# Retention scores from each head's own 32 rows on four row strips, instead of zero-masked 128-row keys

## The chip, the cores and the metric

One core of one Trainium2 chip runs the whole program. The metric is the device time of one execution in microseconds, as the median of several runs. The engines of the core are TensorE (PE, its weight loads PEld), VectorE (DVE), ScalarE (ACT), GpSimd (POOL) and SyncE (SP), which start the DMA transfers. They run side by side and wait for each other through semaphores.

## The reference: what is computed

The program is a decoder of two layer groups on x of 8 x 256 x 128: retention, a depooling cross layer, experts, then a convolution layer, cross attention, experts. The change touches the first of them, retention, with four heads of 32 query/key and 64 value columns. In the kernel's terms it computes, for each batch row of 256 positions and each head h:

```
xn        = layernorm(x)
q, k      = rotary(xn Wq), rotary(xn Wk)        (decay factors folded into the rotary tables)
v, gate   = xn Wv, silu(xn Wg)
scores_h  = k_h q_h^T, lower triangle kept      (contraction over the 32 rows of head h)
o_h       = scores_h v_h, rms-normalised, times gate times gain
x         = x + o Wo
```

All of it is float32.

## The kernel before

**Tiling and stages.** x lies in on-chip memory as 16 tiles of 128 tokens. `retention_layer` works through them in four rounds (`turns(..., PAIRS, body)`), each of four tiles, which are two batch rows of 256 tokens. Each engine has its own instruction stream with its order written out by hand. The streams meet at semaphores, and TensorE writes into eight banks of accumulator memory that are reused within a round (line 393).

**A round on TensorE** (lines 423 to 466). It waits for the rotated q and k (L425) and for all of v and gate (L426). Then it makes the scores: for each of the two batch rows s and four heads h one matmul for keys 0 to 127 against all 256 queries (L434) and one for keys 128 to 255 against the later 128 queries (L435), both into one bank of its own for (s, h). The keys come from `kT_head`, which holds for each head all 128 rows of kT with the rows of the other three heads set to zero, so that a contraction over 128 rows gives one head's scores. For s = 1 it first waits until the previous round's result has been added to x (L429), since the banks 5, 6, 7 and 0 are free only then. Then come the value matmuls of s = 0, behind four masked scores (L439), and of s = 1, behind eight (L445 to L447: 24 matmuls). Their outputs go to banks 1 and 6, which are also scores banks. Behind them the next round's projections are issued (`project`: transposes L338, q/k L413, v/gate L418), then the transposes of the gated output (L456, seen as L338), and the output projection (L464).

**A round on the other engines.** ScalarE squares the value outputs (L499), copies the transposed input and v and gate (L476, L483, L484), copies the transposed output (L506), and then runs `part_k` (L486 to L491): once kT is there, four activations over 128x512, each copying kT with a per-row scale of one or zero into one head's part of `kT_head`. TensorE waits for them one by one in s = 0 (L432). VectorE begins a round with the addition of the round before (L570), normalises the next tiles (L191, called in L542), and then multiplies each of the eight scores banks by the causal mask (L546). Later come a sum of squares, an inverse root in small steps, the scaling of the output (L563) and the rotary products of the next round (L530). GpSimd multiplies the output by the gain (L600), adds up q and k of the next round (L588), and prepares the next gain (L596).

Round 0 differs in that no addition precedes it and its tiles are normalised early. Round 3 has no next tiles to normalise and no projections to make. After round 3 a block ends, and the depool layer starts with its own streams.

A float32 matmul shows as two records of TensorE and two weight loads in the trace.

Of the kernel before, what the change touches and what calls it, by code (L numbers as in the profile page):

```python
# [8 lines left out]
ACT = mybir.ActivationFunctionType  # L9
# [6 lines left out]
P = 128  # L16
B, S, D = 8, 256, 128
# [4 lines left out]
WIDE = PAIR * P  # L22
# [4 lines left out]
RH, RQK, RV = 4, 32, 64  # L27
CAUSAL = 384
# [54 lines left out]
def turns(engine, n, body):  # L83

    body(0, True)
    with engine.Fori(1, n - 1) as i:
        body(i, True)
    body(n - 1, False)
# [37 lines left out]
def wait_last_round(engine, sem, value):  # L126

    if not isinstance(value, int) or value > 0:
        engine.wait_ge(sem, value)
# [205 lines left out]
def transpose_tiles(pe, bank, tiles, ident, n=PAIR):  # L335

    for j in range(n):
        ins = pe.transpose(bank[:, j * P:(j + 1) * P], tiles(j), ident)  # L338
    return ins


def retention_layer(core):

    nc, arg, x, ident, bank = core.nc, core.arg, core.x, core.ident, core.bank
    with ExitStack() as ctx:
        def sb(name, shape, dt=F32):
            return core.sb(ctx, "ret_" + name, shape, dt)

        def sem(name):
            return core.layer_sem("ret_" + name)  # L350
# [5 lines left out]
        rot = sb("rot", [P, 4, WIDE])  # L356
        qT = sb("qT", [P, WIDE])
        kT = sb("kT", [P, WIDE])
        kT_head = sb("kT_head", [P, RH, WIDE])
        v = sb("v", [P, PAIR, RH * RV])  # L360
        gate = sb("gate", [P, PAIR, RH * RV])
        gain = sb("gain", [P, PAIR, RH * RV])
# [11 lines left out]
        qk_ready = sem("qk_ready")  # L374
        rot_ready = sem("rot_ready")
        qk_rotated = sem("qk_rotated")
        k_parted = sem("k_parted")
        vg_ready = sem("vg_ready")
        vg_read = sem("vg_read")
        gain_ready = sem("gain_ready")  # L380
        scores_ready = sem("scores_ready")
# [11 lines left out]
        SCORES, QK, VG, O = ((1, 2, 3, 4), (6, 7, 0, 5)), (2, 3, 4, 7), (5, 0, 2, 3), (1, 6)  # L393
# [3 lines left out]
        @block.sync  # L397
        def _(sp):
            for layer in LOAD_ORDER:
                for buffer, source in core.loads[layer]:  # L400
                    sp.dma_start(buffer, source).then_inc(core.loaded[layer], 16)

        @block.tensor
        def _(pe):
            core.wait_loaded(pe, "ret")

            def project(i):

                pe.wait_ge(xn_ready, 4 * i + 4)
                transpose_tiles(pe, bank[0], lambda j: xn[:, j, :], ident[:, :]).then_inc(xn_turned, 1)  # L410
                pe.wait_ge(xnT_ready, i + 1)
                for a in range(4):
                    pe.matmul(bank[QK[a]][:, :], wqk[:, a, :], xnT[:, :], start=True, stop=True).then_inc(qk_ready, 1)  # L413
                for j in range(PAIR):
                    if j >= 2:

                        pe.wait_ge(rot_ready, 4 * i + j - 1)
                    pe.matmul(bank[VG[j]][:, :], xnT[:, j * P:(j + 1) * P], wvg[:, :],  # L418
                              start=True, stop=True).then_inc(vg_ready, 1)

            project(0)

            def body(i, more):

                pe.wait_ge(qk_rotated, 2 * i + 2)  # L425
                pe.wait_ge(vg_read, 8 * i + 8)  # L426
                for s in range(2):
                    if s == 1:
                        wait_last_round(pe, y_added, i)  # L429
                    for h in range(RH):  # L430
                        if s == 0:
                            pe.wait_ge(k_parted, 4 * i + h + 1)  # L432
                        at, bk = s * S, bank[SCORES[s][h]]
                        pe.matmul(bk[:, 0:S], kT_head[:, h, at:at + P], qT[:, at:at + S], start=True, stop=True)  # L434
                        pe.matmul(bk[:, S:CAUSAL], kT_head[:, h, at + P:at + S], qT[:, at + P:at + S],  # L435
                                  start=True, stop=True).then_inc(scores_ready, 1)

                for s in range(2):
                    pe.wait_ge(scores_masked, 8 * i + 4 * s + 4)  # L439
                    bk = bank[O[s]]  # L440
                    for h in range(RH):
                        vh = slice(h * RV, (h + 1) * RV)
                        out0 = bk[:, h * RV:(h + 1) * RV]
                        out1 = bk[:, S + h * RV:S + (h + 1) * RV]
                        pe.matmul(out0, scores[:, s, h, 0:P], v[:, 2 * s, vh], start=True, stop=True)  # L445
                        pe.matmul(out1, scores[:, s, h, P:S], v[:, 2 * s, vh], start=True, stop=False)
                        mm = pe.matmul(out1, scores[:, s, h, S:CAUSAL], v[:, 2 * s + 1, vh], start=False, stop=True)  # L447
                    mm.then_inc(o_ready, 1)
                if more:
                    project(i + 1)  # L450

                    pe.wait_ge(rot_ready, 4 * i + 8)

                pe.wait_ge(o_gated, i + 1)
                for a in range(2):
                    transpose_tiles(pe, bank[OT[a]], lambda j: o[:, j, a * P:(a + 1) * P],  # L456
                                    ident[:, :]).then_inc(o_turned, 1)
                if more:

                    pe.wait_ge(vg_read, 8 * i + 10)  # L460
                pe.wait_ge(oT_ready, 2 * i + 2)
                for j in range(PAIR):
                    for a in range(2):
                        mm = pe.matmul(bank[Y][:, j * P:(j + 1) * P], oT[:, a, j * P:(j + 1) * P], wo[:, a, :],  # L464
                                       start=(a == 0), stop=(a == 1))
                mm.then_inc(y_ready, 1)
            turns(pe, PAIRS, body)

        @block.scalar
        def _(act):  # L470
            core.wait_loaded(act, "ret")
            act.preload_act_table(ACT.Silu)

            def copy_projections(i):
                act.wait_ge(xn_turned, i + 1)
                act.activation(xnT[:, :], bank[0][:, :], ACT.Copy).then_inc(xnT_ready, 1)  # L476
                for j in range(PAIR):
                    act.wait_ge(vg_ready, 4 * i + j + 1)
                    bk = bank[VG[j]]
                    if j == 0:  # L480

                        wait_last_round(act, gain_ready, i)
                    act.activation(v[:, j, :], bk[:, 0:RH * RV], ACT.Copy).then_inc(vg_read, 1)  # L483
                    act.activation(gate[:, j, :], bk[:, RH * RV:], ACT.Silu).then_inc(vg_read, 1)  # L484

            def part_k(i):  # L486

                wait_last_round(act, scores_ready, 8 * i)
                act.wait_ge(qk_rotated, 2 * i + 2)
                for h in range(RH):  # L490
                    act.activation(kT_head[:, h, :], kT[:, :], ACT.Copy, scale=core.head_rows[:, h:h + 1]).then_inc(k_parted, 1)  # L491

            copy_projections(0)
            part_k(0)

            def body(i, more):
                for s in range(2):
                    act.wait_ge(o_ready, 2 * i + s + 1)
                    act.activation(osq[:, 2 * s:2 * s + 2, :],  # L499
                                   bank[O[s]][:, :].rearrange("p (j n) -> p j n", j=2),  # L500
                                   ACT.Square).then_inc(osq_ready, 1)
                if more:
                    copy_projections(i + 1)
                for a in range(2):
                    act.wait_ge(o_turned, 2 * i + a + 1)
                    act.activation(oT[:, a, :], bank[OT[a]][:, :], ACT.Copy).then_inc(oT_ready, 1)  # L506
                if more:
                    part_k(i + 1)
            turns(act, PAIRS, body)

        @block.vector
# [1480 lines left out]
def store_x(core, out):  # L1992

    with ExitStack() as ctx:
# [4 lines left out]
        def _(sp):  # L1999
            sp.dma_start(out.rearrange("(t p) d -> p t d", p=P), core.x[:, :, :]).then_inc(stored, 16)  # L2000
            sp.wait_ge(stored, 16)


LAYERS = [retention_layer, depool_layer, first_expert_layer, conv_layer, cross_attention_layer,
          second_expert_layer]

# [151 lines left out]
```

## Time and profile before

| | |
|---|---|
| median of 3 runs | 895.11 us (890.87 to 895.16) |
| profiled execution, first to last instruction (span) | 886.0 us |
| retention layer in it | up to about 122.3 us |
| TensorE busy over the span | 71% |
| VectorE, ScalarE, GpSimd busy | 51%, 28%, 27% |
| mean granted TensorE clock | 0.813 |

For the profiled execution the span is the time at hand; no total is given beside it. The median of the runs stands 9.1 us above it, and the lowest run 4.9 us above it. How to read it: the shares of busy time are averages over six layers with different limits, and only the first 122 us are touched by the change, so it is the timeline of those that has to be followed. A timeline row has start, length, engine, line, operation and operands, a count where rows are merged, and in brackets how long the engine sat idle before and who released it. Records of one engine may overlap, so the distance of starts tells the pace and the length tells the latency.

### The profile page before, as it was taken

What the parts mean: (1) busy time and instruction counts of PE and PEld (TensorE: products, weight loads), DVE (VectorE), ACT (ScalarE), POOL (GpSimd) and SP (SyncE); (2) the same over time, 40 slices, a digit from 0 to 9 for tenths busy, and PEclk for the clock granted to TensorE, in tenths of its full rate; (3) what the DMA queues carried; (4) which work ended last, traced back from release to release, by engine and by line L of the source; (5) the groups of instructions that cost most, each with busy time, mean ns of one, the idle gap of its engine ahead of it and who ended that gap; (6) DMA issues with size and microseconds to landing.
All of it is one profiled execution on the core that took longest, in us unless ns stands there. A gap on an engine that the chain in (4) does not pass through costs nothing. (4 is left out here: it accounts for less than half of the span.)

```text
span 886.0 us, 12367 instructions
## 1 busy us (share of the span) xinstructions
PE 629.5 (71%) x3316; PEld 486.6 (55%) x3317; DVE 451.9 (51%) x1168; ACT 250.2 (28%) x491; POOL 243.5 (27%) x350
## 2 busy tenths in 40 slices
PE   3999724589430888237727999999973746999990
PEld 1677624478320777226625868686852423666660
DVE  4555529762761333365365364655536653555554
ACT  0333343010211555100002433324222204555540
POOL 0133316211076577302150000000000671444441
PEclk9999955555555999759878999999985557999996
DMA  9940000000112222400000000000001121111115
GB/s 323 307 199 0 1 1 0 1 0 1 66 51 72 64 71 71 120 0 1 0 24 24 1 24 2 24 0 1 0 1 66 48 63 38 42 42 42 42 30 151
DMA packets 43498, 44.55 MB, mean 50 GB/s; under 512 B 7949, under 2 KB 38031, under 8 KB 42735
## 3 DMA queue, kind: packets, MB, share of 16 engines
q1 hardware_dynamic: 33543, 32.15, 11.6%
q0 software_dynamic: 4544, 9.35, 3.2%
q10 hardware_dynamic: 5376, 2.63, 1.1%
q8 instruction: 17, 0.28, 0.1%
q14 instruction: 18, 0.15, 0.1%
HBM read 31.73 MB, written 12.37 MB: 50 GB/s over the span
## 5 line engine op out<-in xcount | busy, mean ns | idle before, releaser
L1964 POOL DMA_INDIRECT outputs<-ffn_y,ffn_to_row x78 | 76.7, 984 | 29.2 <-POOL ffn_waited L1963 13.7
L1910 DVE TENSOR_TENSOR ffn_h<-ffn_clipped,psum 128x176 f32<-128x176 f32 (+1 forms) x78 | 40.0, 512 | 76.4 <-ACT ffn_clipped L1750 26.5
L1946 POOL DMA_INDIRECT slot_rows<-ffn_xn_all,ffn_slot_i x64 | 62.6, 978 | 58.6 <-ACT ffn_xn_all L1722 39.8
L1686 PE MATMUL psum<-ffn_down,ffn_hT 128*128 (+1 forms) x468 | 65.6, 276 | 1.2 <-DVE ffn_y L1917 1.1
L1348 ACT ACTIVATE xat_prob<-psum 128x512 f32<-128x512 f32 x64 | 38.2, 597 | 90.9 <-PE psum L1295 90.9
L1670 PE MATMUL psum<-ffn_up,ffn_rowT 128*128 x156 | 62.0, 480 | 0.0
L1936 POOL COPY ffn_xn_all<-ffn_output_rows 128x32 uint32<-128x32 uint32 x2 | 0.5, 241 | 218.8 <-remote 200.3
L1686 PEld LDWEIGHTS psum<-ffn_down,ffn_hT 128*128 128x128 f32 (+1 forms) x468 | 58.3, 191 | 2.1 <-issue 2.0
L1672 PE MATMUL psum<-ffn_up,ffn_rowT 128*128 x156 | 59.4, 463 | 0.0
L1664 PE MATMUL psum<-ret_ident,ffn_row 128*128 128x128 f32 x78 | 23.1, 296 | 49.0 <-DMA ffn_row<-slot_rows 47.8
L1417 DVE RECIPROCAL xat_updT<-psum 128x512 f32<-128x512 f32 x8 | 26.9, 3356 | 60.4 <-PE psum L1254 60.1
L1274 PE MATMUL psum<-xat_kT_head,xat_qT 128*128 128x256 f32 x256 | 56.0, 379 | 0.8 <-DVE xat_qT L1379 0.8
L1295 PE MATMUL psum<-xat_qT_less,xat_kT_head 128*128 128x256 f32 x256 | 55.9, 379 | 0.0
L1274 PEld LDWEIGHTS psum<-xat_kT_head,xat_qT 128*128 128x128 f32 x256 | 48.3, 190 | 8.1 <-DVE xat_qT L1379 1.7
L1295 PEld LDWEIGHTS psum<-xat_qT_less,xat_kT_head 128*128 128x128 f32 x256 | 48.3, 190 | 6.4
L1400 DVE TENSOR_REDUCE xat_top<-psum 128x4 f32<-128x1024 f32 x32 | 39.2, 1226 | 18.2 <-PE psum L1274 18.2
L1904 DVE TENSOR_SCALAR ffn_clipped<-psum 128x512 f32<-128x512 f32 x39 | 27.0, 691 | 31.6 <-PE psum L1670 31.6
L1760 ACT ACTIVATE ffn_hT<-psum 88x256 f32<-88x256 f32 (+1 forms) x78 | 38.1, 489 | 10.4 <-PE psum L1679 9.4
L1679 PEld LDWEIGHTS psum<-ret_ident,ffn_h 128*128 128x128 f32 (+1 forms) x234 | 28.9, 135 | 21.6 <-issue 20.1
L1664 PEld LDWEIGHTS psum<-ret_ident,ffn_row 128*128 128x128 f32 x78 | 11.5, 147 | 52.9 <-issue 49.7
L1672 PEld LDWEIGHTS psum<-ffn_up,ffn_rowT 128*128 128x128 f32 x156 | 28.9, 196 | 19.2 <-issue 19.2
L1679 PE MATMUL psum<-ret_ident,ffn_h 128*128 128x128 f32 (+1 forms) x234 | 38.5, 274 | 0.1
(316 smaller groups left out, 1288.3 us busy)
## 6 DMA issues: line engine op xcount, KB each, us to landing
ffn_row<-slot_rows SPq DMA_DIRECT2D x78, 64.5 KB, 1.8
ffn_up<-in_ffn_up SPq DMA_DIRECT2D x1, 4096.0 KB, 13.1
dep_ctx<-in_ctx SPq DMA_DIRECT2D x1, 2048.0 KB
ffn_down<-in_ffn_down SPq DMA_DIRECT2D x1, 2048.0 KB, 16.6
ffn_got<-outputs SPq DMA_DIRECT2D x8, 256.0 KB, 5.7
ffn_got<-outputs ACTq DMA_DIRECT2D x8, 256.0 KB, 6.3
xat_ctxT<-in_ctxT SPq DMA_DIRECT2D x4, 512.0 KB, 3.7
ffn_blank<-in_blank SPq DMA_DIRECT2D x2, 967.5 KB, 4.7
```

The lines of the kernel that those rows point to most:

```text
L1274: mm = pe.matmul(psum[:, (6, 0)[c] + h % 2, g * S:(g + 1) * S], qT[:, g, j * P:(j + 1) * P], kT_head[:, h, g, at:at + S], start=True, stop ...
L1295: mm = pe.matmul(bank[RING[n % 4]][:, t * S:(t + 1) * S], kT_head[:, h % 4, g, at + t * P:at + (t + 1) * P], qT_less[:, g, at:at + S], sta ...
L1348: act.activation(prob[:, s, h, :, :], bank[RING[n % 4]].rearrange("p (a t) -> p a t", a=2), ACT.Exp, scale=XD ** -0.5).then_inc(probs_read ...
L1400: vec.tensor_reduce(top[:, j, :, MAX_ROW + 2 * c * HEAD_ROWS:MAX_ROW + (2 * c + 1) * HEAD_ROWS + 1:HEAD_ROWS] .rearrange("p g h -> p h g") ...
L1670: pe.matmul(bank[GATE[s]][:, 0:width], rowT[:, s, :], w["up"][:, bass.ds(at, width)], start=True, stop=True).then_inc(gate_ready, 1)
L1672: pe.matmul(bank[UP[s]][:, 0:width], rowT[:, s, :], w["up"][:, bass.ds(at + width, width)], start=True, stop=True).then_inc(up_ready, 1)
L1679: mm = pe.transpose(bank[HT][0:chunk, c * P:(c + 1) * P], h[:, s, c * chunk:(c + 1) * chunk], ident[:, :])
L1686: mm = pe.matmul(bank[OUT][:, 0:D], hT[:, s, c * P:(c + 1) * P], w["down"][:, bass.ds(at + c * D, D)], start=(c == 0), stop=(c == chunks - 1))
L1760: act.activation(hT[:, s, :], bank[HT][0:chunk, 0:chunks * P], ACT.Copy).then_inc(hT_ready, 1)
L1910: vec.tensor_tensor(h[:, s, :], clipped[:, s, 0:width], bank[UP[s]][:, 0:width], ALU.mult).then_inc(h_ready, 1)
L1946: pool.indirect_dma_start(out=rows_d, out_offset=bass.IndirectOffsetOnAxis(ap=slot_i[:, k, t:t + 1], axis=0), in_=xn_all[:, k, t, :], in_o ...
L1964: pool.indirect_dma_start(out=outputs_d, out_offset=bass.IndirectOffsetOnAxis(ap=to_row[:, lane:lane + 1], axis=0), in_=y[:, lane, :], in_ ...
```

## The change

The buffer `kT_head`, the semaphore `k_parted`, the waits for it and the sixteen activations of `part_k` are removed. TensorE reads each head's own 32 rows directly from kT and qT, so each scores matmul contracts over 32 rows, at row offset 0, 32, 64 or 96. In each s the four matmuls of 256 columns are now issued head by head first, and then the four of 128 columns; the semaphore for a head's scores is still raised by its second matmul. The number and the shapes of the outputs, the banks and all other waits stay.

```diff
--- before.py
+++ after.py
@@ -356,7 +356,6 @@
         rot = sb("rot", [P, 4, WIDE])
         qT = sb("qT", [P, WIDE])
         kT = sb("kT", [P, WIDE])
-        kT_head = sb("kT_head", [P, RH, WIDE])
         v = sb("v", [P, PAIR, RH * RV])
         gate = sb("gate", [P, PAIR, RH * RV])
         gain = sb("gain", [P, PAIR, RH * RV])
@@ -374,7 +373,6 @@
         qk_ready = sem("qk_ready")
         rot_ready = sem("rot_ready")
         qk_rotated = sem("qk_rotated")
-        k_parted = sem("k_parted")
         vg_ready = sem("vg_ready")
         vg_read = sem("vg_read")
         gain_ready = sem("gain_ready")
@@ -427,12 +425,14 @@
                 for s in range(2):
                     if s == 1:
                         wait_last_round(pe, y_added, i)
+                    at = s * S
                     for h in range(RH):
-                        if s == 0:
-                            pe.wait_ge(k_parted, 4 * i + h + 1)
-                        at, bk = s * S, bank[SCORES[s][h]]
-                        pe.matmul(bk[:, 0:S], kT_head[:, h, at:at + P], qT[:, at:at + S], start=True, stop=True)
-                        pe.matmul(bk[:, S:CAUSAL], kT_head[:, h, at + P:at + S], qT[:, at + P:at + S],
+                        rows = slice(h * RQK, (h + 1) * RQK)
+                        pe.matmul(bank[SCORES[s][h]][:, 0:S], kT[rows, at:at + P], qT[rows, at:at + S],
+                                  start=True, stop=True)
+                    for h in range(RH):
+                        rows = slice(h * RQK, (h + 1) * RQK)
+                        pe.matmul(bank[SCORES[s][h]][:, S:CAUSAL], kT[rows, at + P:at + S], qT[rows, at + P:at + S],
                                   start=True, stop=True).then_inc(scores_ready, 1)
 
                 for s in range(2):
@@ -483,15 +483,7 @@
                     act.activation(v[:, j, :], bk[:, 0:RH * RV], ACT.Copy).then_inc(vg_read, 1)
                     act.activation(gate[:, j, :], bk[:, RH * RV:], ACT.Silu).then_inc(vg_read, 1)
 
-            def part_k(i):
-
-                wait_last_round(act, scores_ready, 8 * i)
-                act.wait_ge(qk_rotated, 2 * i + 2)
-                for h in range(RH):
-                    act.activation(kT_head[:, h, :], kT[:, :], ACT.Copy, scale=core.head_rows[:, h:h + 1]).then_inc(k_parted, 1)
-
             copy_projections(0)
-            part_k(0)
 
             def body(i, more):
                 for s in range(2):
@@ -504,8 +496,6 @@
                 for a in range(2):
                     act.wait_ge(o_turned, 2 * i + a + 1)
                     act.activation(oT[:, a, :], bank[OT[a]][:, :], ACT.Copy).then_inc(oT_ready, 1)
-                if more:
-                    part_k(i + 1)
             turns(act, PAIRS, body)
 
         @block.vector
```

## Rows read from the trace of the kernel before

**Rows 1.** The page's first line and the granted TensorE clock in 40 slices.

```profile
span 886.0 us, 12367 instructions
...
PEclk9999955555555999759878999999985557999996
```

**Rows 2.** Timeline of VectorE: start us, length us, engine, line, operation, count [idle before <-releaser].

```profile
28.76 5.14 DVE L546 TENSOR_TENSOR ret_scores<-psum,ret_causal 128x384 f32<-128x384 f32 x8 [3.10 <-PE psum L435]
...
52.01 1.12 DVE L191 TENSOR_SCALAR ret_xn<-x_x,ret_ln_mean,ret_ln_r 128x128 f32 x4 [0.39 <-DVE x_x L570]
53.04 3.80 DVE L546 TENSOR_TENSOR ret_scores<-psum,ret_causal 128x384 f32<-128x384 f32 x8
...
75.92 3.80 DVE L546 TENSOR_TENSOR ret_scores<-psum,ret_causal 128x384 f32<-128x384 f32 x8
...
97.33 4.94 DVE L546 TENSOR_TENSOR ret_scores<-psum,ret_causal 128x384 f32<-128x384 f32 x8
```

**Rows 3.** Group of the masks, 0 to 140 us: count | busy us, mean ns | idle before.

```profile
L546 DVE TENSOR_TENSOR ret_scores<-psum,ret_causal 128x384 f32<-128x384 f32 x32 | 16.4, 552 | 4.4 <-PE psum L435 3.1
```

**Rows 4.** Timeline of TensorE's matmuls, 27 to 102 us.

```profile
27.83 0.67 PE L434 MATMUL psum<-ret_qT,ret_kT_head 128*128 128x256 f32 x2 [1.45 <-ACT ret_kT_head L491]
...
28.56 0.60 PE L434 MATMUL psum<-ret_qT,ret_kT_head 128*128 128x256 f32 x2
28.99 0.38 PE L435 MATMUL psum<-ret_qT,ret_kT_head 128*128 128x128 f32 x2
...
33.14 0.33 PE L445 MATMUL psum<-ret_v,ret_scores 128*128 128x64 f32 x2
...
38.45 0.61 PE L338 MATMUL psum<-ret_ident,ret_xn 128*128 128x128 f32 x4
...
50.73 0.60 PE L434 MATMUL psum<-ret_qT,ret_kT_head 128*128 128x256 f32 x2
...
55.98 0.33 PE L445 MATMUL psum<-ret_v,ret_scores 128*128 128x64 f32 x2
...
78.75 0.33 PE L445 MATMUL psum<-ret_v,ret_scores 128*128 128x64 f32 x2
...
101.51 0.33 PE L445 MATMUL psum<-ret_v,ret_scores 128*128 128x64 f32 x2
```

**Rows 5.** Timeline of ScalarE, round 0.

```profile
26.70 0.38 ACT L484 ACTIVATE ret_gate<-psum 128x256 f32<-128x256 f32 x1
26.96 2.55 ACT L491 ACTIVATE ret_kT_head<-ret_kT,ret_head_rows 128x512 f32<-128x512 f32 x4
```

**Rows 6.** Timeline of GpSimd, end of round 0.

```profile
48.02 1.27 POOL L588 TENSOR_TENSOR ret_kT<-ret_rot 128x512 f32<-128x512 f32 x1
```

**Rows 7.** Timeline of TensorE's matmuls in the cross attention: four column strips.

```profile
513.56 1.09 PE L1309 MATMUL psum<-xat_prob,xat_v 128*32 128x256 f32 x16
```

**Rows 8.** Groups of weight loads, 160 to 222 us: busy us, mean ns, idle before.

```profile
L694 PEld LDWEIGHTS psum<-dep_win,dep_xnT 128*128 128x128 f32 x32 | 8.0, 310 | 3.6 <-issue 3.6
L693 PEld LDWEIGHTS psum<-dep_bin,dep_ones 1*128 1x128 f32 x32 | 8.0, 308 | 9.7 <-issue 9.7
```

**Rows 9.** Timeline of TensorE's matmuls in the depool layer, half clock.

```profile
170.67 0.79 PE L693 MATMUL psum<-dep_bin,dep_ones 1*128 1x128 f32 x2
171.39 0.80 PE L694 MATMUL psum<-dep_win,dep_xnT 128*128 128x128 f32 x2
```

**Rows 10.** Timeline of TensorE's matmuls in the convolution, three waits.

```profile
416.80 3.72 PE L1046 MATMUL psum<-conv_idft,conv_spec 128*128 128x256 f32 x16 [2.69 <-POOL conv_spec L1136]
...
429.84 6.42 PE L1046 MATMUL psum<-conv_idft,conv_spec 128*128 128x256 f32 x16 [2.70 <-POOL conv_spec L1136]
...
445.44 5.41 PE L1046 MATMUL psum<-conv_idft,conv_spec 128*128 128x256 f32 x16 [4.84 <-POOL conv_spec L1136]
```

**Rows 11.** Timeline of TensorE's matmuls: projections at either clock.

```profile
16.24 6.71 PE L413 MATMUL psum<-ret_xnT,ret_wqk 128*128 128x512 f32 x8 [0.69 <-ACT ret_xnT L476]
...
39.79 3.70 PE L413 MATMUL psum<-ret_xnT,ret_wqk 128*128 128x512 f32 x8 [0.73 <-ACT ret_xnT L476]
```

## The prediction

> **What bounds the kernel now.** I read the page first, for the span and the clock by slices [rows 1]. The first slices, where retention runs, are at full clock, the fall comes behind them. Then I read the timeline of each engine through the four rounds. The reader is to see who is last at the value matmuls (L445), because from there a round is one serial chain: value matmuls, squares, inverse root, scaling (L563), gain on GpSimd, transposes, output projection, addition. What the value matmuls gain, the program gains.
>
> In round 0 TensorE waits 1.45 us for the first part of `kT_head`, makes the scores from 27.83 to 33.14, and goes on to the values without a pause [rows 4]. VectorE masks at TensorE's pace, eight in 5.14 us, behind a wait of 3.10 us [rows 2]. In rounds 1 and 2 VectorE comes late instead: it has first to add and to normalise, so that its masks start at 53.04 and 75.92, over 2 us behind the scores, and then run unhindered, eight in 3.80 us [rows 2, 4]. A mask takes 0.55 us in the mean [rows 3], so one follows the other every (3.80 - 0.55) / 7 = 0.46 us. In round 3 there is nothing to normalise, masks start at 97.33 and are again paced by TensorE, 4.94 us [rows 2]. In all four rounds the values start the moment the scores end: TensorE's scores are the last arrival everywhere.
>
> **The change, part by part.** *part_k goes.* Four activations per round, 2.55 us of ScalarE [rows 5]. In round 0 the first of them (a quarter of the four, 0.64, and a little) ends 0.7 us after it starts at 26.96. Without it TensorE waits for the last gate copy, which ends at 26.70 + 0.38 = 27.08, and scores start at about 27.24 with the 0.16 us that a release took before. In rounds 1 to 3 kT is there at 48.02 + 1.27 = 49.29, but scores start at 50.73, back to back with the output projection: here the activations were hidden by the projection, and their removal is worth nothing [rows 4, 6].
>
> *Scores on row strips.* Now a 256-column matmul advances the stream by 28.99 - 28.56 = 0.43 us, and a head by (33.14 - 27.83) / 8 = 0.66 us, so a 128-column one by 0.23 [rows 4]. No row shows row strips. The slow bound is no overlap, 2.66 us for four heads. The fast bound comes from the nearest row, four column strips in the cross attention: 8 float32 matmuls of 256 columns, 16 records, in 1.09 us, where one after the other they would be 8 x 0.43 = 3.4 us [rows 7]. About four ran side by side. I take that: a batch row's scores then take 0.43 + 0.23 = 0.66 us instead of 2.66. The first head's scores are ready about 0.85 us after the start (both matmuls and the 0.27 us latency of the last record), near the 0.93 us of now (27.83 to 28.76).
>
> *Then masks set the pace.* The values of s = 0 need four masks: 3 x 0.46 + 0.55 = 1.94 us, plus 0.06 for the release. Those of s = 1 need all eight, 3.80 us, and come 2.66 us after (half of 33.14 to 38.45 [rows 4]); 1.94 + 0.06 + 2.66 is more than 3.80, so the second wait costs nothing.
> - Round 0: first mask 27.24 + 0.85 = 28.09, values at 30.09 instead of 33.14: 3.05 us.
> - Round 1: masks stay at 53.04, values at 55.04 instead of 55.98: 0.94 us.
> - Round 2: 75.92 + 2.00 = 77.92 instead of 78.75: 0.83 us.
> - Round 3: masks stay at 97.33, values at 99.33 instead of 101.51: 2.18 us.
>
> Sum 7.0 us. No DMA is added or moved, and the later layers start behind the end of retention, so they shift with it. Behind TensorE's new waits only its own value matmuls and the next projections are queued, and all of these belong to the chain already shifted. The banks of s = 1 wait for the addition as before. In round 3, that comes at 97.33, and the strips need 0.7 us from there, long before the fifth mask.
>
> *Changing between full rows and strips.* One place in this trace goes from a one-row matmul (L693) to a full one (L694), at half clock: 0.72 us for 128 columns, 0.36 at full clock, against 0.23 for a plain one. That is 0.13 us per change, at most [rows 4, 9]. The Trainium skill (TensorEngine Tiling (Array Packing), Tiling Modes) says that a change of tiling mode drains the array, which speaks against the change; it names no price. Two changes a round stand in TensorE's slack behind masks, so I count nothing. If that cover were gone, they would cost up to 8 x 0.13 = 1.0 us.
>
> *The clock.* The slack is new: in rounds 1 and 2 TensorE makes its scores by about 50.73 + 1.3 + 0.4 and then stands idle for some 2.6 us. In the convolution there are three comparable waits before the same 16 matmuls [rows 10]. After 2.69 us they took 3.72 us, at full clock. After 2.70 us they took 6.42, and after 4.84 us 5.41: the clock had fallen to its 1.2 GHz level, a price of 2.70 or 1.69 us. So a wait of this size keeps the clock or loses it, about evenly. With two such waits I take one fall, at 1.7 us (here the stream is dense before and after the wait, so the shorter low stretch is nearer). Bounds: none, and two at 2.70.
>
> **Sum.** 886.0 - 7.0 + 1.7 = 880.7 us of span. The median shown stands 9.1 us over the span, so 889.8 us.
>
> **The rivals.**
> *Wide strips, no fall* (0.23): 895.1 - 7.0 = 888.1. *Wide, two falls* (0.12): 888.1 + 3.4 = 891.5, or 893.5 at the higher price.
>
> *Weight loads set the pace* (0.18). Value matmuls, of only 64 columns, advance by 5.31 / 48 = 0.111 us per record, not by their columns: a full weight load each [rows 4]. If strip loads queue like that, a batch row's 16 loads take 1.78 us instead of 0.66. A one-row load took as long as a full one, 308 and 310 ns [rows 8]. First scores then come 0.46 us later. Round 0: TensorE ends at 27.24 + 3.56 = 30.8, with the change 30.95, gain 2.2. Rounds 1 and 2: TensorE ends at about 54.5, before the masks, gain 0.94 and 0.83, and hardly any idle time, so no fall. Round 3: start 101.51 - 5.3 = 96.2, end 96.2 + 3.56 and two changes, 100.0, gain 1.5. Sum 5.5, and 889.6. Against it: column strips do overlap their loads. The Trainium skill (TensorE: Matmul & The Clock Gate, LDWEIGHTS) has a load's time go by its columns and not its rows, and agrees with the two groups; by its rule of 128 columns at 1.2 GHz, an estimate of 107 ns per load, the result would be this rival's.
>
> *The strips don't overlap* (0.11). TensorE needs 5.3 us as before. Round 0 gains about 0.5 from the earlier start; rounds 1 to 3 lose two changes of 0.13 us each, 0.8 in all. Result 895.4: no difference. For it: no row shows row strips in this kernel.
>
> *The clock stays low* (0.06), the case on the slower side. The place is the mask wait of rounds 1 and 2: if the clock falls there and the thinner rounds don't win it back, everything in a round runs at half clock. The projections took 6.71 us at that level against 3.70, 3.0 more [rows 11]; by the same ratio, 1.8, the values take 4.3 more, v and gate 2.9, so 10 us a round. It decides from the point where losses pass 7.0 us: one such round, or three falls at 2.70. Two such rounds give 888.1 + 20 = 908. Against it: the dense value matmuls and projections, 13 us in a row, follow each wait, and after the longer wait of [rows 10] 16 matmuls took 5.41 us where at half clock all through they would take 3.72 x 1.8 = 6.7, so the clock was back before their end.
>
> **How the numbers follow.** Forecast (wide, one fall) 0.27; the rest, 0.03, is what I haven't thought of. Something like 0.5%, 4.5 us, is what a measurement of this kernel can tell from no change; the three runs spread over 4.3 us, and a shift of the later layers' start may move their clock steps by as much. Faster by over that: no fall (most of 0.23), the forecast (about 0.2 of 0.27, since 5.3 is just over 4.5), loads (0.13), two falls a little: 0.57. Slower: the last rival, 0.06. Same: 0.37. The range goes from 888.1 less 2.6 for that spread, 885.5, to the case without overlap, 895.4, with a little above it: 896.
>
> **What would show it.** Right: ScalarE's group of L491 is gone; the four matmuls of L434 start within some tens of ns of each other; masks run at 0.46 us in all rounds; values start 2.0 us after the first mask, at 77.9 less the earlier rounds' gain in round 2; a TensorE wait of about 2.6 us on VectorE's masks in rounds 1 and 2; a low clock in one of them. Loads as the pace: records of the strips 0.11 us apart, and no such wait. Without overlap: 0.2 us apart, and values right behind the scores. Wrong altogether: masks that take longer while strips write other banks, or a low clock throughout.

## The result: slower by 1%, with the clock at half speed for a part of every round

The changed kernel takes 905.86 us (median of 14 runs, 895.24 to 912.72) where the kernel before takes 894.38 us (14 runs beside them, 890.00 to 896.32). The ratio is 1.010, 95% interval 1.0072 to 1.0121; it leaves out the five executions that were over 1.5% above the fastest one, the profiled one among them, and the two medians as they stand are 1.3% apart. The forecast was 889.8 us, with 896 as the end of its range.

The first and the clock line of the page of the profiled execution (908.95 us, span 907.1), to be held against [rows 1]:

```profile
span 907.1 us, 12337 instructions
...
PEclk9678755556555799858786999999995566999996
```

The granted clock, full in the first five slices before, is broken up in slices 2 to 5 (slice 6, the end of retention, is low in both kernels). The stretches one by one, in the windows view of the changed kernel (columns: stretch and its length in us, busy us and count of TensorE, its loads, VectorE, ScalarE, GpSimd, then the granted clock, the DMA share and GB/s):

```profile
30.30:44.00 13.70, 13.01 (x48) 10.39 (x48) 5.03 (x17) 1.79 (x3) 0.00 (x0) 0.50 0.98 319
44.00:57.60 13.60, 10.23 (x73) 6.71 (x72) 6.78 (x16) 3.61 (x10) 7.16 (x4) 1.00 0.91 383
57.60:74.70 17.10, 16.41 (x56) 12.41 (x56) 8.42 (x25) 1.79 (x3) 1.87 (x1) 0.50 0.00 1
...
88.30:102.00 13.70, 13.01 (x47) 10.03 (x47) 6.02 (x21) 1.79 (x3) 0.23 (x1) 0.50 0.00 0
...
115.70:136.10 20.40, 11.46 (x53) 10.87 (x53) 5.15 (x18) 2.39 (x4) 2.34 (x1) 0.50 0.01 1
```

Four falls to the lower level of 1.2 GHz, one per round, each from 14 to 20 us long, with TensorE busy for 95% of the first three: it works nearly all the time, at half speed. The fourth differs. In the kernel before, too, the clock falls in round 3, but only behind the value matmuls, at about 107.7 us, while TensorE waits 8.26 us for the gated output; the change brings this fall forward into the values. TensorE's timeline shows what precedes a fall and what ends it:

```profile
26.10 0.71 PE L431 MATMUL psum<-ret_qT,ret_kT 32*128 32x256 f32 x8 [0.84 <-ACT ret_gate L484]
26.61 0.43 PE L435 MATMUL psum<-ret_qT,ret_kT 32*128 32x128 f32 x8
26.83 0.64 PE L431 MATMUL psum<-ret_qT,ret_kT 32*128 32x256 f32 x8
27.26 0.43 PE L435 MATMUL psum<-ret_qT,ret_kT 32*128 32x128 f32 x8
29.03 0.43 PE L445 MATMUL psum<-ret_v,ret_scores 128*128 128x64 f32 x2 [1.34 <-DVE ret_scores L536]
...
30.20 0.51 PE L447 MATMUL psum<-ret_v,ret_scores 128*128 128x64 f32 x2
30.50 0.64 PE L445 MATMUL psum<-ret_v,ret_scores 128*128 128x64 f32 x2
...
38.19 1.06 PE L338 MATMUL psum<-ret_ident,ret_xn 128*128 128x128 f32 x4
39.93 5.69 PE L411 MATMUL psum<-ret_xnT,ret_wqk 128*128 128x512 f32 x8 [0.69 <-ACT ret_xnT L476]
...
52.83 0.71 PE L431 MATMUL psum<-ret_qT,ret_kT 32*128 32x256 f32 x8
...
57.04 0.43 PE L445 MATMUL psum<-ret_v,ret_scores 128*128 128x64 f32 x2 [2.43 <-DVE ret_scores L536]
...
86.83 0.44 PE L445 MATMUL psum<-ret_v,ret_scores 128*128 128x64 f32 x2 [2.40 <-DVE ret_scores L536]
...
113.67 0.43 PE L445 MATMUL psum<-ret_v,ret_scores 128*128 128x64 f32 x2 [1.11 <-DVE ret_scores L536]
```

Compare with [rows 4]. The four strips run side by side: eight records of 256 columns from 26.10 to 26.61, the whole of a batch row's scores in 0.73 us instead of 2.66. Then TensorE stands for 1.34 us in round 0, 2.43 and 2.40 in rounds 1 and 2, 1.11 in round 3. The value matmuls start at 0.22 us a pair, and from 30.50 on they take 0.43: the clock fell 1.3 us into them. They stay slow to their end at 38.19, and so do most of the projections behind them, which take 5.69 us instead of 3.70; the clock is back at 44.0, inside these projections.

VectorE's timeline shows that the masks did what was expected, eight in 3.8 us in every round:

```profile
27.03 3.81 DVE L536 TENSOR_TENSOR ret_scores<-psum,ret_causal 128x384 f32<-128x384 f32 x8 [2.50 <-PE psum L435]
...
55.04 3.80 DVE L536 TENSOR_TENSOR ret_scores<-psum,ret_causal 128x384 f32<-128x384 f32 x8
...
111.66 3.81 DVE L536 TENSOR_TENSOR ret_scores<-psum,ret_causal 128x384 f32<-128x384 f32 x8
```

**Where the time went.** From these starts, round by round. In round 0 the values start 4.1 us earlier (29.03 for 33.14), but 1.1 of that is only the first rise of the clock, which came earlier in this execution (the last gate copy ends at 25.96 instead of 27.08). From the scores' start to the values, rounds 1 to 3 became shorter by 1.0, 0.9 and 2.2 us; 8.3 in all. The values became slower: 9.16 us in round 0 (29.03 to 38.19) against 5.31, and 3.9, 4.5, 3.6 and 3.2 us in the four rounds, 15.2 in all. The stretch from the next transposes to the next scores (38.19 to 52.83, 14.64 us against 12.28) became slower by 2.4, 3.4 and 2.7, 8.5 in all. Net 15.1 with 0.3 us less at the tail: retention ends at 137.4 us instead of 122.3. The four falls cost 23.7 us: 6.2, 7.9 and 6.3 in the first three rounds, and 3.2 in round 3, where only the values can become slower. The earlier values gain 8.3. The remaining 6.0 us of the two spans' difference lie in the later layers, whose code is the same; in the profiles below that remainder takes from 763 to 773 us without relation to the change, so a single profile says nothing there.

The spans differ by 21.1 us and the medians only by 11.5, because the two profiled executions aren't typical. In every run a time stands 1.8 or 1.9 us above its span, so the one of before, with 886.0 us, stands for about 887.8 us, 6.6 below its median, and that of the changed kernel, 908.95 us, is 3.1 above its own. How many falls the other thirteen executions had isn't known. The fastest, 895.2 us, lies 7 us above a kernel without falls (888.0 us, e1_fill128), which by the prices above leaves room for about one.

### The profile page after: what moved, and what is told of

Read it like the earlier page. It is cut to its first block and busy times, and to the rows that moved or that the text cites. A ratio compares the mean times of both kernels' runs of the same rounds, so it can differ in the third digit from the quotient of the medians.

```text
span 907.1 us, 12337 instructions
## 1 busy us (share of the span) xinstructions
PE 642.4 (71%) x3316; PEld 495.3 (55%) x3317; DVE 451.1 (50%) x1168; ACT 240.1 (26%) x475; POOL 242.9 (27%) x350
## 3 DMA queue, kind: packets, MB, share of 16 engines
q1 hardware_dynamic: 33543, 32.15, 11.5%
```

## Experiments

The theories. **Idle theory:** TensorE, done with its scores early, stands and waits for masks, and that drops the clock, whatever the rows. **Strip theory:** 32-row matmuls side by side, or the change of tiling, are what drops it. **Thin-work theory:** what was lost is streamed columns, and a gap filled with few columns would not help. The times are medians, each ratio is to the kernel before in the same session (892 to 895 us), "end" is the start of the last statistics of retention on VectorE in the profiled execution.

| kernel | time us | ratio (95%) | low clock before the end of values, round 3 | end us |
|---|---|---|---|---|
| before | 894.4 | | none | 122.3 |
| changed | 905.9 | 1.010 (1.007 to 1.012) | in 4 rounds | 137.4 |
| e4_quarter | 904.7 | 1.011 (1.007 to 1.014) | in 4 rounds | 137.7 |
| e6_no_part | 890.2 | 0.997 (0.994 to 0.999) | none | 120.4 |
| e1_fill128 | 888.0 | 0.993 (0.990 to 0.996) | none | 114.9 |
| e2_fill64 | 887.0 | 0.991 (0.988 to 0.994) | none | 114.6 |
| e3_fill_strips | 889.5 | 0.995 (0.993 to 0.998) | none | 114.9 |
| e7_gap_round0 | 892.7 | 0.998 (0.995 to 1.001) | none in the profile | 114.3 |
| e8_gap_mid | 902.9 | 1.010 (1.006 to 1.013) | in rounds 1 and 2 | 129.1 |
| e9_half_fill | 893.7 | 0.999 (0.996 to 1.002) | in round 2 | 120.5 |
| e11_wide_values | 891.8 | 0.997 (0.994 to 0.999) | short, in rounds 1 and 2 | 118.8 |
| e5_hybrid | 883.7 | 0.987 (0.982 to 0.992) | none | 116.6 |
| e10_hybrid_again | 885.6 | 0.992 (0.989 to 0.995) | none | 115.9 |

### e4_quarter: the gap without strips

```diff
 # kernel before, no part_k
-                    for h in range(RH):
...
-                        pe.matmul(bk[:, 0:S], kT_head[:, h, at:at + P], qT[:, at:at + S], start=True, stop=True)
+                    at, bk = s * S, bank[SCORES[s][0]]
+                    pe.matmul(bk[:, 0:S], kT[:, at:at + P], qT[:, at:at + S], start=True, stop=True)
+                    pe.matmul(bk[:, S:CAUSAL], kT[:, at + P:at + S], qT[:, at + P:at + S],
+                              start=True, stop=True).then_inc(scores_ready, RH)
```

> No strips here: 128-row matmuls as before the change, but of head 0 alone (the scores of heads 1 to 3 are left out, the masks read what lies in their banks) and no part_k, so TensorE is busy with scores for about 1.3 us a round and then waits for the masks, as in the changed kernel. Idle theory (the clock falls because TensorE has so little to do between projection and values, whatever the rows): the clock falls in each round, low stretches of about 14 to 20 us as in the changed kernel, time 900 to 910 us. Strip theory (32-row matmuls side by side, or their change of tiling, are what the clock doesn't reward): the clock stays at its high level in retention, values start 2 us after the first mask, time 886 to 889 us.

904.7 us. Its timeline and windows:

```profile
26.42 0.67 PE L429 MATMUL psum<-ret_qT,ret_kT 128*128 128x256 f32 x2 [0.84 <-ACT ret_gate L479]
...
29.35 0.43 PE L440 MATMUL psum<-ret_v,ret_scores 128*128 128x64 f32 x2 [1.39 <-DVE ret_scores L531]
...
31.00:44.60 13.60, 12.91 (x46) 9.93 (x45) 5.25 (x17) 1.79 (x3) 0.34 (x1) 0.50 1.06 371
...
85.60:102.70 17.10, 16.41 (x59) 12.92 (x60) 8.16 (x25) 1.79 (x3) 1.02 (x1) 0.50 0.00 0
```

128-row matmuls and no strips (one head's scores in place of four), the same waits (1.39 us in round 0, then 2.44, 2.42 and 1.06), a fall in each round, the same end of retention within 0.2 us. The strips are acquitted; the gap behind them is enough.

### e6_no_part: the activations alone

```diff
 # kernel before
-                        if s == 0:
-                            pe.wait_ge(k_parted, 4 * i + h + 1)
...
-                        pe.matmul(bk[:, 0:S], kT_head[:, h, at:at + P], qT[:, at:at + S], start=True, stop=True)
+                        pe.matmul(bk[:, 0:S], kT[:, at:at + P], qT[:, at:at + S], start=True, stop=True)
...
-                if more:
-                    part_k(i + 1)
```

> The kernel of before without the sixteen activations, on whole 128 rows of kT (heads mixed, so the masking to one head's rows is left out). Both theories: the activations were hidden in rounds 1 to 3 and worth 0.6 us in round 0, clock high through retention, time 894 us, no difference from before. If ScalarE's part were what mattered: 888 us or less.

890.2 us, 0.35% under the kernel before (0.06 to 0.64%), rather more than the 0.6 us expected. In the profile retention ends 2.0 us earlier. Of this 1.5 is the last gate copy in round 0, earlier by an earlier first rise of the clock, and 0.5 is left, close to the 0.6. No low clock before the end of the values of round 3. So the activations have no part in the loss, and in retention they are worth what was expected; the rest of the 4.9 us between the medians is not explained by the profile.

### e1_fill128, e2_fill64, e3_fill_strips: the gap filled in three ways

```diff
 # changed kernel; e2 with 64 for 128
                     for h in range(RH):
                         rows = slice(h * RQK, (h + 1) * RQK)
-                        pe.matmul(bank[SCORES[s][h]][:, S:CAUSAL], kT[rows, at + P:at + S], qT[rows, at + P:at + S],
-                                  start=True, stop=True).then_inc(scores_ready, 1)
+                        mm = pe.matmul(bank[SCORES[s][h]][:, S:CAUSAL], kT[rows, at + P:at + S], qT[rows, at + P:at + S],
+                                       start=True, stop=True)
+                        if s == 1 and h == RH - 1:
+                            for _ in range(5 if isinstance(i, int) else 9):
+                                mm = pe.matmul(bank[5][:, CAUSAL:CAUSAL + 128], ident[:, :], ident[:, 0:128],
+                                               start=True, stop=True)
+                        mm.then_inc(scores_ready, 1)
```

> The changed kernel with 5 (rounds 0 and 3) or 9 (rounds 1 and 2) additional 128-row matmuls of 128 columns behind the scores of s = 1, into the unused columns of the last bank, 1.1 and 2.0 us of otherwise idle time; nobody reads them. Idle theory: clock high through retention, the values start as early as in the changed kernel, retention ends about 7 us earlier than before, time 887 to 889 us. Strip theory: the strips are still there, but full rows fill the gap, so a fall is possible though less likely, 888 to 900 us. If falls come from elsewhere: 903 to 910 us as in the changed kernel.

> As e1_fill128, but each additional matmul streams 64 columns, not 128. Value matmuls of 64 columns run at 0.22 us, as those of 128 do, so the gap is filled for the same time with half the columns. Idle theory in its plain form (standing still is what costs the clock): clock high through retention, 887 to 889 us, as e1_fill128. Thin-work theory (the clock looks at columns streamed, not at time busy): low stretches in some or all rounds, 892 to 906 us.

```diff
 # e3: changed kernel, scores of s = 1 are announced by the last set
+                        fills = 4 if isinstance(i, int) else 8
+                        for n in range(fills):
+                            for h in range(RH):
+                                rows = slice(h * RQK, (h + 1) * RQK)
+                                mm = pe.matmul(bank[SCORES[1][h]][:, CAUSAL:512], ident[rows, :], ident[rows, :],
+                                               start=True, stop=True)
```

> As e1_fill128, but the gap is filled with 32-row matmuls on the four strips (4 or 8 sets of four, 128 columns). Plain idle theory: clock high, 887 to 889 us. Strip theory (row strips side by side don't hold the clock): low stretches in every round, 900 to 910 us.

888.0, 887.0 and 889.5 us: work that nobody reads makes the changed kernel 2% faster (905.9 us) and takes it below the kernel before. The windows of the first and the third:

```profile
20.00:35.00 15.00, 14.13 (x107) 10.44 (x105) 7.86 (x15) 3.59 (x10) 4.92 (x3) 1.00 1.02 288
35.00:57.00 22.00, 20.20 (x143) 14.90 (x142) 13.29 (x36) 5.38 (x14) 7.13 (x4) 1.00 0.92 353
```

```profile
20.00:101.80 81.80, 71.90 (x657) 52.75 (x655) 48.28 (x123) 19.88 (x49) 26.32 (x15) 1.00 0.45 149
```

Full clock from 20 to 101.8 us, with strips in the gap as with full rows, and in e2_fill64 (20 to 101.3 us) with half the columns as well. What is left of the waits ahead of the values is 0.64 us or less. Both the strip theory and the thin-work theory, as far as the fall goes, fail. In e1_fill128 retention ends 7.5 us earlier than before, of which 1.1 is the early first rise; the change's own gain is 6.3 us.

### e7_gap_round0, e8_gap_mid, e9_half_fill: how long a gap, and what one costs

```diff
 # e1_fill128; e8: (5 if isinstance(i, int) else 0), e9: (2 if isinstance(i, int) else 5)
-                            for _ in range(5 if isinstance(i, int) else 9):
+                            for _ in range((0, 9, 9, 5)[i] if isinstance(i, int) else 9):
```

> As e1_fill128, but round 0 without filling matmuls, so its wait of 1.3 us before the values is there again. This prices one fall: idle theory says one low stretch of about 14 us that starts some 1.3 us into the values of round 0, none in rounds 1 to 3, and about 5.5 us on top of e1_fill128 (22 us of loss over four rounds), 893 to 894 us. If the fall in round 0 is what leads to those of later rounds: low stretches in all rounds, over 900 us. If a 1.3 us wait alone is harmless in this kernel: 888 us.

> As e1_fill128, but rounds 1 and 2 without filling matmuls, so the wait of 2.4 us before their values stays. Idle theory with a price per fall: two low stretches of about 14 to 17 us, one from each of the two waits and none from rounds 0 and 3, each 7 us: 888 + 14 = 902 us. If the price of before stood (1.7 to 2.7 us a fall): 892 us.

> As e1_fill128, but 2 (rounds 0 and 3) and 5 (rounds 1 and 2) filling matmuls in place of 5 and 9, so that waits of about 0.9 and 1.1 us stay. Idle theory: waits of this length were harmless in the kernel before (0.83 us before the output projection), so the clock stays high in most executions, 888 to 891 us. If any stand of about 1 us between scores and values is enough: 900 us or more.

With a gap in round 0 alone the ten times are 884.7, 884.9 and 887.3, and then seven from 890.8 to 895.4. The profile is of the first kind, and here the expectation, one low stretch, failed: the wait is there and the clock holds.

```profile
28.50 0.43 PE L450 MATMUL psum<-ret_v,ret_scores 128*128 128x64 f32 x2 [1.34 <-DVE ret_scores L541]
...
20.00:45.00 25.00, 21.25 (x126) 13.38 (x125) 14.47 (x34) 8.02 (x21) 9.99 (x7) 1.00 1.01 319
```

Up to the values of round 0 this is the changed kernel, whose profile has the same wait of 1.34 us and a fall behind it. So a wait of 1.34 us loses the clock in one execution and not in another. That the other seven had a fall is not shown: no profile caught one, and the kernel before, without a fall in its retention profile, has times from 890.0 to 896.3 us in the same session. With the gaps of rounds 1 and 2 the times are at 902.9, and the profile has just two falls:

```profile
51.47 0.60 PE L450 MATMUL psum<-ret_v,ret_scores 128*128 128x64 f32 x2 [2.42 <-DVE ret_scores L541]
...
81.24 0.43 PE L450 MATMUL psum<-ret_v,ret_scores 128*128 128x64 f32 x2 [2.41 <-DVE ret_scores L541]
...
51.60:68.60 17.00, 16.31 (x58) 12.92 (x59) 8.05 (x25) 1.79 (x3) 0.91 (x1) 0.50 0.27 105
...
82.40:95.90 13.50, 12.81 (x48) 10.36 (x48) 5.41 (x21) 1.79 (x3) 0.00 (x0) 0.50 0.00 0
96.00:116.40 20.40, 16.64 (x127) 12.89 (x125) 10.11 (x24) 4.81 (x12) 7.16 (x4) 1.00 0.00 1
```

Retention ends at 129.1 instead of 114.9 us, 14.2 us for two falls (0.4 of it a later first rise), and the medians differ by 14.9: 7 us each, as expected. One by one, from the start of the values to the output projection, the falls cost 7.7 us (17.0 us low) and 6.1 us (13.6 us low). Round 3, filled, holds: here a fall doesn't pass on to the next round. With half the filling, waits of 0.70, 1.12 and 1.09 us in rounds 0 to 2, the profile shows one fall, in round 2:

```profile
30.18 0.43 PE L450 MATMUL psum<-ret_v,ret_scores 128*128 128x64 f32 x2 [0.70 <-DVE ret_scores L541]
...
52.20 0.43 PE L450 MATMUL psum<-ret_v,ret_scores 128*128 128x64 f32 x2 [1.12 <-DVE ret_scores L541]
...
74.26 0.43 PE L450 MATMUL psum<-ret_v,ret_scores 128*128 128x64 f32 x2 [1.09 <-DVE ret_scores L541]
...
22.20:76.70 54.50, 47.56 (x336) 33.93 (x334) 33.41 (x86) 13.36 (x34) 18.13 (x11) 1.00 0.61 208
76.80:87.00 10.20, 9.51 (x36) 7.56 (x35) 3.44 (x15) 1.79 (x3) 0.00 (x0) 0.50 0.00 0
```

This fall is shorter, 10.2 us, and costs 4.4 us. The expectation, high clock in most executions, was too hopeful: the times are 886.6 to 887.7 three times and 892.4 to 896.0 seven times. The profiled execution has a mean clock of 0.797, four others of the slow seven 0.797 to 0.800, all the rest 0.805 to 0.810; so about half of the executions probably had a fall. About 1 us ahead of the values is already in the doubtful region, and of two nearly equal waits (1.12 and 1.09) one kept the clock and one didn't.

### e11_wide_values: what brings the clock back

```diff
 # e8_gap_mid
-                        vh = slice(h * RV, (h + 1) * RV)
-                        out0 = bk[:, h * RV:(h + 1) * RV]
-                        out1 = bk[:, S + h * RV:S + (h + 1) * RV]
+                        w = min(h, 2) * RV
+                        vh = slice(w, w + 2 * RV)
+                        out0 = bk[:, w:w + 2 * RV]
+                        out1 = bk[:, S + w:S + w + 2 * RV]
```

> As e8_gap_mid, with its two waits of 2.4 us, but each value matmul streams 128 columns of v in place of 64 (the outputs of neighbouring heads overlap, so heads 2 and 3 are mixed: that part of the computation is changed). At full clock this costs no time, since 64-column matmuls already advance by 0.111 us a record. Thin-recovery theory (after a fall the value matmuls, though back to back, are too thin in columns to bring the clock back, so the low level lasts until the projections): the low stretches shrink from 14 to 17 us to 3 to 7 us and end within the values, time 890 to 896 us. If being busy is all that counts for the return as well: low stretches of 14 to 17 us as in e8_gap_mid, 902 to 903 us.

```profile
51.57 0.61 PE L451 MATMUL psum<-ret_v,ret_scores 128*128 128x128 f32 x2 [2.42 <-DVE ret_scores L542]
...
54.53 0.63 PE L452 MATMUL psum<-ret_v,ret_scores 128*128 128x128 f32 x2
...
55.30 0.39 PE L451 MATMUL psum<-ret_v,ret_scores 128*128 128x128 f32 x2
...
59.99 3.70 PE L411 MATMUL psum<-ret_xnT,ret_wqk 128*128 128x512 f32 x8 [0.74 <-ACT ret_xnT L482]
...
51.80:55.20 3.40, 3.40 (x18) 3.40 (x18) 2.35 (x8) 0.00 (x0) 0.00 (x0) 0.50 1.02 439
55.20:75.60 20.40, 16.38 (x110) 11.15 (x110) 11.01 (x29) 5.33 (x13) 7.13 (x4) 1.00 0.05 15
75.70:79.10 3.40, 3.40 (x18) 3.40 (x18) 2.18 (x8) 0.00 (x0) 0.00 (x0) 0.50 0.00 0
```

891.8 us instead of 902.9. The falls come at the same places (51.8 here, 51.6 in e8_gap_mid), behind the same waits. But they last 3.4 us instead of 17.0 and 13.6, and the pairs are back at 0.22 us from 55.30, in the middle of the values; the projections take their 3.70 us. Each of the two falls now costs 1.7 us from the start of the values to the output projection (17.46 us against 15.78 in e1_fill128), in place of 7.7 and 6.1. Twice the columns in the same number of matmuls, and the kernel is 1.2% faster. The 64-column value matmuls of this kernel can hold a high clock but didn't win back a lost one in any profile. This part of the thin-work theory stands.

### e5_hybrid and e10_hybrid_again: strips where they pay

```diff
 # kernel before
+                    if s == 0:
+                        for h in range(RH):
+                            rows = slice(h * RQK, (h + 1) * RQK)
+                            pe.matmul(bank[SCORES[s][h]][:, 0:S], kT[rows, 0:P], qT[rows, 0:S], start=True, stop=True)
+                        for h in range(RH):
+                            rows = slice(h * RQK, (h + 1) * RQK)
+                            pe.matmul(bank[SCORES[s][h]][:, S:CAUSAL], kT[rows, P:S], qT[rows, P:S],
+                                      start=True, stop=True).then_inc(scores_ready, 1)
+                        continue
                     for h in range(RH):
-                        if s == 0:
-                            pe.wait_ge(k_parted, 4 * i + h + 1)
+                        pe.wait_ge(k_parted, 4 * i + h + 1)
```

> Strips for s = 0 only, 128-row masked keys (and part_k) for s = 1. TensorE's scores take 0.66 + 2.66 us a round and leave hardly any wait. Idle theory: no fall; gains of 2.6, 0.9, 0.8 and 1.5 us in the four rounds, 5.8 us, time 888.5 us. Strip theory: with half the strips a fall in some rounds, 892 to 903 us.

> e5_hybrid once more with more runs, beside the gap kernels on one chip. It should come out at 882 to 886 us, 1% under the kernel before, with no low clock in retention. If its first figure was a chance of four runs: 888 us, as e1_fill128.

883.7 us (4 runs) and 885.6 us (12 runs, 881.0 to 891.2): ratios 0.987 and 0.992. These are the lowest medians, and the first is 4.8 us under its expectation, but that this form beats the filled ones isn't shown: the 12 runs' interval (0.989 to 0.995) covers e1_fill128's ratio of 0.993. In retention it is even slower than e1_fill128. From the last gate copy of round 0 to the end it takes 90.1 us against 88.9, and 95.2 before, a gain of 5.2 us where 5.8 was expected. The rest lies in the later layers (768 and 764 us against 772), whose code is the same. TensorE is done with s = 0 early, VectorE starts on it, and the full-row matmuls of s = 1 fill the time until four masks are through, with work that is needed:

```profile
26.61 0.71 PE L433 MATMUL psum<-ret_qT,ret_kT 32*128 32x256 f32 x8 [0.84 <-ACT ret_gate L492]
27.11 0.43 PE L436 MATMUL psum<-ret_qT,ret_kT 32*128 32x128 f32 x8
27.47 0.70 PE L442 MATMUL psum<-ret_qT,ret_kT_head 128*128 128x256 f32 x2
...
29.97 0.39 PE L443 MATMUL psum<-ret_qT,ret_kT_head 128*128 128x128 f32 x2
30.19 0.33 PE L453 MATMUL psum<-ret_v,ret_scores 128*128 128x64 f32 x2
...
20.00:101.80 81.80, 73.99 (x465) 54.27 (x463) 47.36 (x120) 29.99 (x65) 26.40 (x15) 1.00 0.43 149
```

In round 0 the values follow with no wait (in rounds 1 and 2 with waits of 0.41 us or less), and the clock is full up to the end of the values of round 3. The step from 27.11 to the full-row matmul at 27.47 also prices the return from strips: it takes 0.36 us, the four 128-column matmuls on strips take about 0.22 (26.61 to 26.83 in the changed kernel), and 0.14 us is left.

## Why the prediction was wrong

- **The activations are free in rounds 1 to 3, 0.6 us in round 0**: right. In round 0 the scores start 0.14 us behind the last gate copy instead of 0.75, in the changed kernel and in e6_no_part, and elsewhere back to back with the output projection (52.83).
- **Strips about four wide**: right. 0.73 us for a batch row in round 0 against the 0.66 taken; the rivals of loads as the pace (1.78) and of no overlap (2.66) fell.
- **Masks set the pace, every 0.46 us, values 2.0 us after the first mask**: right in every round (27.03 to 29.03, 55.04 to 57.04, 111.66 to 113.67).
- **Sum of 7.0 us**: 6.3 in e1_fill128. From addition to addition, rounds 1 and 2 became 0.82 and 0.72 us shorter (0.94 and 0.83 were forecast), round 3 1.9 (2.18), round 0 2.9 with its start (3.05).
- **A change of tiling at 0.13 us at most**: 0.14 in e5_hybrid. In the changed kernel it stood in TensorE's waits, as forecast, and it had no part in the loss, as e4_quarter shows. The Trainium skill (TensorEngine Tiling (Array Packing), Tiling Modes) says that a change of tiling mode drains TensorE; the 0.14 us agree with it, though no run here shows a drain as such.
- **886.0 to the median, 9.1 us**: no constant of the kernel. 1.8 us lie between a span and its time, the rest is that the profiled execution was a fast one. The forecast took the same 9.1 us for both kernels, so the difference that it forecast does not hang on it.
- **The clock, one fall at 1.7 us**: this is the step that failed, in its count and its price. The count: I looked for waits of 2.6 us in rounds 1 and 2 only and took one in two. My own starts gave waits of about 1.5 us in round 0 (28.56 to 30.09) and 1.3 in round 3 (98.0 to 99.33), which I put at nothing. But waits of 1.34 and 1.11 us, as measured there, can do it as well, and in the profiled execution all four did. The rows that I weighed it by, the waits in the convolution, stand before 256-column matmuls; here 64-column ones follow. The price: 6.2 to 7.9 us in rounds 0 to 2 (4.4 in e9_half_fill), not 1.69 to 2.70. I took it that the value matmuls, being back to back, would bring the clock back. They don't, so it stays low through 9 us of values and into the projections; with 128-column values, where it does come back among them, a fall costs the 1.7 us that I had taken (e11_wide_values).
- **The rival "the clock stays low"** named the right mechanism and the right place, with 0.06. It asked for low rounds to their end and gave 908; what came were low stretches in all rounds of a good half each. Its stated point of decision, losses over 7.0 us, was passed: 23.7. What I held against it, "the dense value matmuls and projections follow each wait", was half false, and just the half that comes first.

## What to carry to other kernels

Before you shorten TensorE's work, look at who is behind it. Where another engine becomes the pace, the time saved turns into standing, and ahead of a stretch of thin matmuls (here 64 columns, which advance no faster than 128) a stand of about 1 us can cost the clock for 10 us or more. Keep the faster form where it releases the next engine early, and let the slower form of the other work, or anything useful, cover the wait, as in e5_hybrid; price a fall by the work that follows it, not by another stage's rows.

## What the runs showed of the hardware

- Float32 matmuls of 32 rows on four row strips run side by side: eight records of 256 columns in 0.51 us (26.10 to 26.61), then 0.43 us (26.83 to 27.26), against 1.74 us for four full-row ones in turn. The 128-column weight loads of the strips don't queue at the 0.111 us of full-row loads.
- TensorE can be busy for 95% of a stretch and be held at 1.2 GHz for all of it (57.6 to 74.7 us, busy 16.41 of 17.10).
- After a fall within 24 value matmuls of 64 columns the clock stayed low for 10.2 to 17.1 us (rounds 0 to 2 of the changed kernel, e4_quarter, e8_gap_mid, e9_half_fill), and with 128 columns for 3.4 us, twice in one profile.
- Equal waits kept the clock in one case and lost it in another: 1.34 us in e7_gap_round0 and in the changed kernel, 1.12 and 1.09 us in e9_half_fill. What decides between them is left open, and so is how often each happens.
